# Attention's query and key stacks as two fp32r parts in 32-row quadrants, with the maximum's job first in each step

### What is the reference?

```python
xn = _layernorm(x)                       # x: (2, 1024, 256)
x = x + attention(xn) + ffn(xn)

def attention(x):                        # H, KVH, D = 32, 8, 8
    Q = (x @ Wq.T).reshape(b, s, H, D)
    K = (x @ Wk.T).reshape(b, s, KVH, D)
    V = (x @ Wv.T).reshape(b, s, KVH, D)
    Q, K = _apply_rope(Q, cos, sin), _apply_rope(K, cos, sin)
    K, V = jnp.repeat(K, 4, axis=2), jnp.repeat(V, 4, axis=2)
    scores = jnp.einsum('bqhd,bkhd->bhqk', Q, K) / math.sqrt(D)
    probs = jax.nn.softmax(scores, axis=-1)
    out = jnp.einsum('bhqk,bkhd->bqhd', probs, V).reshape(b, s, H * D)
    return out @ Wo.T

def ffn(xf):                             # E = 8 experts, top 2, F = 128, FS = 256
    shared = jax.nn.silu(xf @ shared_gate) * (xf @ shared_up) @ shared_down
    probs = jax.nn.softmax(xf @ router_w, axis=-1)
    topk_vals, topk_ids = jax.lax.top_k(probs, TOP_K)
    combine = zeros.at[arange(N)[:, None], topk_ids].add(topk_vals)
    gated = jax.nn.silu(jnp.einsum('nd,edf->enf', xf, w_gate))
    up = jnp.einsum('nd,edf->enf', xf, w_up)
    y = jnp.einsum('enf,efd->end', gated * up, w_down)
    return shared + jnp.einsum('ne,end->nd', combine, y)
```

### Which lines change?

The stacks are made of two fp32r parts (high and the rest), three pairs of them, so that 26 rows hold one stack and four stacks fit the array in quadrants of 32 rows; eight stacks are two sets, the second filled through DRAM. Maxima are split into two parts. The spreading weights are built on the chip by GpSimd, not loaded. All ten gate/up blocks stand in the job list: the lead has twelve halves, one ahead of each maximum, which are six blocks, the two plain ones first; the other four stand among the steps, one in each of the first four groups. In each step the maximum's job comes ahead of the score's. The values matmuls of the later tokens follow the spreading of the queries.

```diff
-QPART = (0, 0, 0, 1, 2, 1)
-KPART = (2, 1, 0, 0, 0, 1)
+QUADS = 2
+IN_QUAD = KV // QUADS
+SQ = P // IN_QUAD
+MR = 2
+QPART = (0, 0, 1)
+KPART = (1, 0, 0)
 NP = len(QPART)
 SR = NP * D
-MR = 3
-SH = P // 2
-PAIRS = KV // 2
 ROWS_USED = MR + SR
...
-LOGIT_BANK, Q_BANK, V_BANK, K_BANK = 0, 1, 6, COLLECT
+PLAIN = 2
+
+LOGIT_BANK, Q_BANK, V_BANK, K_BANK = 0, 1, 1, COLLECT
 TURN_BANK = [2, 3, 4, 5]
 Q_SPREAD = [2, 3, 4, 5]
-K_SPREAD = [0, 1, 6, 7]
-PLAIN = 2
-PLAIN_BANK = [1, 2]
+K_SPREAD = [6, 7, 2, 3]
...
+def place_of(v):
+
+    return v // 4, v // 2 % 2, v % 2
+
+
+def group(v, e):
+
+    quad, _, h = place_of(v)
+    return quad * IN_QUAD + h * 2 + e
+
+
 def build_jobs():
 
-    jobs = []
-    ffn = PLAIN
+    jobs = [("half", 0)]
     for m in range(LEAD):
         jobs.append(("max", m))
         if m == UNITS + 1:
             jobs.append(("turn", 0))
         if m == 2:
             jobs.append(("comb", 0))
-        if m % 2 == 1 and ffn < FT:
-            jobs.append(("ffn", ffn))
-            ffn += 1
+        if m + 1 < LEAD:
+            jobs.append(("half", m + 1))
+    ffn = LEAD // 2
     for i in range(STEPS + LAG):
+        if LEAD + i < MAXIMA:
+            jobs.append(("max", LEAD + i))
         if i < STEPS:
             jobs.append(("score", i))
         if i % KT == TURN_AT and i // KT + 1 < KV:
             jobs.append(("turn", i // KT + 1))
-        if LEAD + i < MAXIMA:
-            jobs.append(("max", LEAD + i))
         if i >= LAG:
             jobs.append(("values", i - LAG))
-        if i % KT == KT // 2 and ffn < FT:
-            jobs.append(("ffn", ffn))
+        if i % KT == KT // 2 - 1 and ffn < FT:
+            jobs += [("half", 2 * ffn), ("half", 2 * ffn + 1)]
             ffn += 1
     return jobs + [("out", t) for t in range(OT)]
 
 
 JOBS = build_jobs()
-WIDTH = {"max": 2, "score": 2, "values": 0, "turn": 1, "ffn": 1, "out": 1, "comb": 1}
+WIDTH = {"max": 2, "score": 2, "values": 0, "turn": 1, "half": 1, "out": 1, "comb": 1}
 OWNER, PLACE = [], {}
-for job in JOBS:
+for kind, n in JOBS:
+    if kind == "half" and n % 2:
+        continue
+    job = ("ffn", n // 2) if kind == "half" else (kind, n)
     PLACE[job] = len(OWNER)
-    OWNER += [job] * WIDTH[job[0]]
+    OWNER += [job] * WIDTH[kind]
 
 
...
-        q_stacks = nc.dram_tensor("q_stacks", (P, NP, 2, OWN), BF16).ap()
-        k_stacks = nc.dram_tensor("k_stacks", (P, NP, 2, CW), BF16).ap()
+        q_stacks = nc.dram_tensor("q_stacks", (P, NP, 2, OWN), F32).ap()
+        k_stacks = nc.dram_tensor("k_stacks", (P, NP, 2, CW), F32).ap()
...
-        parts = sb("parts", [P, 2, 3, BLK], BF16)
-        q_stack = sb("q_stack", [P, PAIRS, 2, 2, OWN], BF16)
-        k_stack = sb("k_stack", [P, PAIRS, S], BF16)
+        parts = sb("parts", [P, 2, 2, BLK], F32R)
+        q_stack = sb("q_stack", [P, QUADS, 2, 2, OWN], F32R)
+        k_stack = sb("k_stack", [P, QUADS, S], F32R)
+        spread = sb("spread", [P, 2, 2, 2, P], F32R)
...
-            def load_q(p):
-                for e in range(2):
-                    sp.dma_start(q_stack[e * SH + MR:e * SH + ROWS_USED, p, :, :, :].rearrange("r t a s -> r (t a) s"),
-                                 rows_of(q_stacks, 2 * p + e, 0, REP)).then_inc(q_in[p], 16)
-
-            def load_k(p):
+                return by_block[:, g * SR:(g + 1) * SR, :].rearrange("c r s -> r c s")
+
+            def load_q():
+                for e in range(IN_QUAD):
+                    to = q_stack[e * SQ + MR:e * SQ + ROWS_USED, 1, :, :, :].bitcast(F32)
+                    sp.dma_start(to.rearrange("r t a s -> r (t a) s"), rows_of(q_stacks, IN_QUAD + e)).then_inc(q_in, 16)
+
+            def load_k():
                 for half in range(2):
-                    for e in range(2):
-                        to = k_stack[e * SH + MR:e * SH + ROWS_USED, p, half * BLK:(half + 1) * BLK]
+                    for e in range(IN_QUAD):
+                        to = k_stack[e * SQ + MR:e * SQ + ROWS_USED, 1, half * BLK:(half + 1) * BLK].bitcast(F32)
                         sp.dma_start(to.rearrange("r (c s) -> r c s", s=CW),
-                                     rows_of(k_stacks, 2 * p + e, half * BLK // CW, (half + 1) * BLK // CW)
-                                     ).then_inc(k_in[p][half], 16)
-
-            for part in range(3):
-                store_parts(0, part)
-            for part in range(3):
-                store_parts(1, part)
-            sp.wait_ge(filled, 3)
-            sp.wait_ge(q_filled, 1)
-            sp.wait_ge(stored[0], 16 * 3)
-            load_q(1)
-            sp.wait_ge(stored[1], 16 * 3)
-            load_k(1)
-
+                                     rows_of(k_stacks, IN_QUAD + e)[:, half * BLK // CW:(half + 1) * BLK // CW, :]
+                                     ).then_inc(k_in[half], 16)
+
+            for r in range(2):
+                for part in range(2):
+                    store_parts(r, part)
+            sp.wait_ge(filled, 4)
             sp.wait_ge(comb_kept, 1)
             sp.dma_start(weights_by_expert.rearrange("e (t p) -> (e t) p", p=P), combT[:, :]).then_inc(comb_stored, 16)
+            sp.wait_ge(stored[0], 16 * 2)
+            load_q()
+            sp.wait_ge(stored[1], 16 * 2)
+            load_k()
             sp.wait_ge(comb_stored, 16)
             sp.dma_start(mix[:, :, :], weights_by_expert.unsqueeze(0).to_broadcast((P, EXP, OWN))).then_inc(mix_in, 16)
-            for p in range(2, PAIRS):
-                load_q(p)
-                load_k(p)
...
+            def spread_ones(r, part, b):
+
+                js = [j for j in range(NP) if (QPART, KPART)[r][j] == part]
+                to = spread[:, r, part, b, :].rearrange("p (e c) -> p e c", e=IN_QUAD)[:, :, MR:ROWS_USED]
+                to = to.rearrange("p e (d j b) -> p e d j b", d=HALF, j=NP)[:, :, :, js[0]:js[-1] + 1, b]
+                ones = rep[:, 0:IN_QUAD * HALF].rearrange("p (e d) -> p e d", e=IN_QUAD)
+                pool.tensor_copy(to, ones.unsqueeze(3).to_broadcast((P, IN_QUAD, HALF, len(js)))).then_inc(spread_set, 1)
+
+            for r in range(2):
+                for part in range(2):
+                    for b in range(2):
+                        spread_ones(r, part, b)
+            pool.memset(neg_parts[:, :, :, :].bitcast(F32), 0.0).then_inc(filled, 1)
+            pool.memset(q_stack[:, 1, :, :, :].bitcast(F32), 0.0).then_inc(filled, 1)
+            pool.memset(k_stack[:, 1, :].bitcast(F32), 1.0).then_inc(filled, 1)
 
...
-            def split_maxima(g):
-
-                neg, rest, part = neg_max[:, g % 2, :, :], neg_rest[:, g % 2, :, :], neg_parts[:, g % 2, :, :, 0:MR]
-                pool.wait_ge(neg_ready, g + 1)
-                if g >= 2:
-                    pool.wait_ge(rows_ready, g - 1)
-                if g == 0:
+            def split_maxima(v):
+
+                h = v % 2
+                own = neg_parts[:, h, :, h * 2 * SQ:(h + 1) * 2 * SQ].rearrange("p r (e c) -> p r e c", e=2)
+                pool.wait_ge(neg_ready, v + 1)
+                if v >= 2:
+                    pool.wait_ge(rows_ready, v - 1)
+                if v == 0:
                     pool.wait_ge(filled, 2)
-                link(pool.tensor_copy(part[:, :, :, 0], neg))
-                link(pool.tensor_tensor(rest, neg, part[:, :, :, 0], ALU.subtract))
-                link(pool.tensor_copy(part[:, :, :, 1], rest))
-                pool.tensor_tensor(part[:, :, :, 2], rest, part[:, :, :, 1], ALU.subtract).then_inc(neg_split, 1)
+                link(pool.tensor_copy(own[:, :, :, 0], neg_max[:, h, :, :]))
+                pool.tensor_tensor(own[:, :, :, 1], neg_max[:, h, :, :], own[:, :, :, 0].bitcast(F32), ALU.subtract
+                                   ).then_inc(neg_split, 1)
 
...
-                if part == 0:
-                    pe.wait_ge(spread_in, 16)
-                pe.wait_ge([part1, part2, part3][part], r + 1)
+                pe.wait_ge((high_part, low_part)[part], r + 1)
                 for b in range(2):
                     for c in range(CHUNKS):
                         rows = slice(c * KV * HALF, (c + 1) * KV * HALF)
-                        last = nc.tensor.matmul(pb((Q_SPREAD, K_SPREAD)[r][c])[:, 0:CW], spread_w[rows, r, part, b, :],
+                        last = nc.tensor.matmul(pb((Q_SPREAD, K_SPREAD)[r][c])[:, 0:CW], spread[rows, r, part, b, :],
                                                 parts[rows, r, part, b * CW:(b + 1) * CW],
-                                                start=(part == 0 and b == 0), stop=(part == 2 and b == 1))
-                if part == 2:
+                                                start=(part == 0 and b == 0), stop=(part == 1 and b == 1))
+                if part == 1:
                     last.then_inc((q_spread, k_spread)[r], 1)
-
-            def gate_up_plain(m):
-                pe.wait_ge(w_gu_in[m], 16)
-                for w in range(2):
-                    for k in range(KE):
```

(180 more changed lines are left out.)

213 lines of the change are left out of this document (93 added, 120 removed).

### What does the profiler show before the change?

One profiled execution on the slowest core, in us unless ns is written; L12 is line 12 of the kernel. 1 busy time (PEld: TensorE's weight loads), 2 busy tenths in 40 slices (PEclk: granted clock), 3 DMA queues, 4 the chain that ended last, 5 costly groups with the idle time before them and its releaser, 6 DMA issues.

```text
span 149.6 us, 2926 instructions; the slowest of 8 cores (142.3 to 149.6 us)
## 1 busy us (share of the span) xinstructions
PE 130.9 (88%) x1134; PEld 62.6 (42%) x1134; DVE 106.0 (71%) x157; ACT 96.2 (64%) x145; POOL 66.5 (44%) x105
## 2 busy tenths in 40 slices
PE   6854789967997879989989999999989999999992
PEld 2243638935584723423522322322323322323991
DVE  5438728512899689589669979989989986371562
ACT  3033650153964577789698898889988989996000
POOL 8100000845661992892894591760896922000000
PEclk9999555579999999999999999999999999999999
DMA  5899991740009990001001001001201001011102
GB/s 87 105 308 330 316 340 57 246 105 0 0 4 338 197 360 21 4 0 37 0 4 35 0 4 35 0 0 39 70 0 39 0 0 37 4 35 53 41 16 70
DMA packets 9741, 12.49 MB, mean 83 GB/s; under 512 B 1136, under 2 KB 7040, under 8 KB 9472
## 3 DMA queue, kind: packets, MB, share of 16 engines
q1 hardware_dynamic: 9296, 11.84, 26.0%
q10 hardware_dynamic: 432, 0.47, 1.4%
HBM read 9.41 MB, written 2.89 MB: 82 GB/s over the span
## 4 chain that ended last, share of the span: by engine, by line
PE 60%; ACT 18%; issue 7%; DMA 7%; DVE 5%; SPq 1%; ACTq 1%; POOL 1%
PE psum L955 17%; ACT probs L587 10%; PE psum L904 9%; PE psum L928 9%; DMA res<-x 7%; PE psum L940 6%; PE psum L978 5%; PE psum L861 4%; PE psum L832 4%; DVE unit_max L733 3%; ACT q_stack L579 3%; PE psum L819 2%; PE psum L797 2%; ACT gu L554 1%; ACT gate L553 1%
## 5 line engine op out<-in xcount | busy, mean ns | idle before, releaser
L733 DVE TENSOR_REDUCE unit_max<-psum 128x2 f32<-128x1024 f32 (+1 forms) x75 | 76.3, 1062 | 11.1 <-PE psum L904 10.7
L587 ACT ACTIVATE probs<-psum 128x1024 f32<-128x1024 f32 (+1 forms) x73 | 64.2, 922 | 7.2 <-PE psum L928 6.4
L955 PE MATMUL psum<-probs,v_aug 128*32 128x256 f32 x512 | 40.7, 391 | 0.5 <-ACT probs L587 0.3
L904 PE MATMUL psum<-k_stack,q_stack 51*128 51x512 bf16 x128 | 29.4, 380 | 4.7 <-ACT probs L587 3.5
L928 PE MATMUL psum<-q_stack,k_stack 51*128 51x512 bf16 x128 | 25.2, 386 | 0.2
L955 PEld LDWEIGHTS psum<-probs,v_aug 128*32 128x32 f32 x512 | 10.1, 108 | 18.1 <-issue 14.2
L928 PEld LDWEIGHTS psum<-q_stack,k_stack 51*128 51x128 bf16 x128 | 6.3, 92 | 25.5 <-issue 14.4
L904 PEld LDWEIGHTS psum<-k_stack,q_stack 51*128 51x128 bf16 x128 | 8.8, 94 | 15.8 <-ACT probs L587 11.8
L425 POOL CAST neg_parts<-neg_max 128x8 bf16<-128x8 f32 x8 | 1.7, 218 | 28.7 <-DVE neg_max L740 28.7
L409 POOL TENSOR_TENSOR w_gu_low<-gu,w_gu_high 128x512 fp32r<-128x512 f32 x8 | 10.0, 1282 | 2.8 <-ACT w_gu_high L558 2.8
L553 ACT ACTIVATE gate<-psum 128x256 f32<-128x256 f32 x10 | 3.8, 383 | 10.5 <-PE psum L940 7.4
(11 more groups left out here) (100 smaller groups left out, 162.0 us busy)
## 6 DMA issues: line engine op xcount, KB each, us to landing
gu<-wgu SPq DMA_DIRECT2D x10, 256.0 KB, 8.6
w_dn<-wdn SPq DMA_DIRECT2D x1, 1280.0 KB, 6.6
res<-x SPq DMA_DIRECT2D x4, 256.0 KB, 8.8
xn<-weights_by_expert SPq DMA_DIRECT2D x1, 1024.0 KB, 5.3
heads_out<-heads SPq DMA_DIRECT2D x8, 128.0 KB, 1.7
q_stack<-q_stacks SPq DMA_DIRECT2D x6, 96.0 KB, 3.8
k_stack<-k_stacks SPq DMA_DIRECT2D x12, 48.0 KB, 3.3
spread_all<-spread SPq DMA_DIRECT2D x1, 384.5 KB, 7.5
```

The costliest lines, as they stand in the source:

```text
L587: act.activation(probs[:, i % PSLOTS, part * BLK:(part + n) * BLK], psum[:, bank:bank + n, :].rearrange("p b n -> p (b n)"), ACT.Exp, scal ...
L733: nc.vector.tensor_reduce(unit_max[:, g % 2, a * OT + qt, part:part + n, kh], psum[:, bank:bank + n, :], AX.X, ALU.max).then_inc(max_done, 1)
L904: last = nc.tensor.matmul(pb((PLACE["max", m] + e) % RING), q_stack[rows, p, t, a, qt * P:(qt + 1) * P], k_stack[rows, p, kh * BLK:(kh + 1 ...
L955: last = nc.tensor.matmul(pb(COLLECT)[h * VW:(h + 1) * VW, 0:OWN], v_aug[:, v // 2 * 2 + e, kt, :], probs[:, i % PSLOTS, h * OWN:(h + 1) * ...
```

### What were the times without the change?

| | before |
|---|---|
| time, median of 3 runs | 147.81 us |
| span of the profiled execution, slowest core | 149.6 us |
| its other cores | 142.3 to 145.1 us |
| TensorE matmul busy | 130.9 us (88%) |
| VectorE busy | 106.0 us (71%) |
| ScalarE busy | 96.2 us (64%) |
| GpSimd busy | 66.5 us (44%) |
| granted clock, mean of that core | 0.943 |

### What did the forecast say?

VectorE's 1.22 us was taken to bound a step, TensorE having about 0.1 us of room. Opening -5.5 and blocks +3.3 gave -2.2; order -2 and loads +2 left 147.8 - 2.2 = 145.6 us; predicted 145.5 us, range 140 to 152.

### Faster or slower?

The edit cost 27.9% of the run time.

The kernel after took 192.23 us (188.42 to 209.64, 4 runs), the one before 148.09 us in the same session. Over the runs in which no core was disturbed the ratio is 1.279, with a 95% interval of 1.271 to 1.288, that is 40 us and more. The profiled execution took 188.42 us, with spans of 182.5 to 186.6 us on the eight cores and mean granted clocks of 0.753 to 0.785 (0.943 to 1.000 before).

What follows compares the result with a forecast made beforehand.

Steps and rivals of the forecast that it cites:

- The opening: Before the first maximum: moving two plain gate/up blocks (3.53 and 1.99 us) into the lead brings it 5.5 us earlier.
- The gate/up blocks in the steps: Among the score steps: two more split gate/up blocks land there at 1.64 us each, adding 3.3 us.
- The order of the jobs: In the steps: with the maximum first, it no longer queues behind a waiting score, gaining 2 us over eight groups.
- The weight loads: In the steps: fp32r loads take 190 ns against 94 ns in bf16; 2 us charged for the turns.
- a rival of 7 us: Both pairs of a step expose longer loads: 1.31 against 1.2 us, 7 us over 64 steps, near 152 us; slower: 0.28.
- The other fear: In the score steps: a pair's two fp32r matmuls might not run side by side, ending later still than 152 us.

### Why was the prediction wrong?

I forecast 145.5 us (140 to 152) by weighing a shorter opening against longer steps, all at full clock. The kernel took 192.23 us.

**The main cause: TensorE halts once, drops to half clock, and its steps on 26 rows don't bring the clock back for some 70 us.** The halt is 5.7 us long at about 99 us, while GpSimd weighs the experts ahead of splitting the maxima of group 4 that TensorE waits for. With the weighing moved behind that split, and nothing else changed ahead of it, the kernel took 157.0 to 157.9 us in the two shortest of four executions: some 31 us of the increase are the halt and what follows from it. The spans of the slowest cores in the two traces differ by 30.6 us: from the turn behind the halt to the end of the last exponential 68.7 us became 45.1 us (23.6 us of half clock), and the turn itself, counted from the first maximum, came 4.7 us sooner. Of the 2.3 us left, 1.6 are a later start of the first maximum and 0.7 lie behind the last exponential. The 10 us by which 157 us still exceed the 147.5 us of the kernel before come from longer steps at full clock, with the gain of the opening taken off; they are told under the weight loads below.

**Both halves of the cause are needed.** The bf16 kernel before, given a halt of 8.3 us at the same place, took 157.1 us: half clock for 6 us of steps, then full. With its score and maximum matmuls cut to the first 26 rows of each stack, still bf16, and the same halt of 8.3 us, it took 184.5 us, at half clock on all cores from the halt until the steps ended. So fewer rows at work are enough to keep the clock down; neither fp32r nor four quadrants are needed for it. Whether it is the number of rows or the number of 32-row strips that hold them (one for each stack here, two before) stays open. The Trainium skill, "TensorE: Matmul & The Clock Gate", section "What's actually happening", states that the throttled level is the default and that activity releases it. The traces agree as far as the default goes: the clock fell to 0.50 in each of the long halts here (5.7 and 8.3 us). That a TensorE busy 100% of the time stayed at 0.50 with 26 rows at work and was back at full clock with 51 is what the two bf16 runs show.

**The step that failed: the fourth gate/up block among the steps was charged as 1.64 us of TensorE's time, and the wait that hangs on it at nothing.** The sum had two more blocks for 3.3 us and nothing besides. I didn't follow what comes after the block at step 27: its hidden part on GpSimd, the weighing of the experts (5.5 us in the kernel before), and only then the split of group 4, whose turn stands at step 30. In the kernel before the weighing was done about 4 us before the maxima of group 4 were there; the late block used up that slack and 5.7 us more. What this term cost was not 3.3 us but 3.3 us and some 31 us. And I had taken half clock in the opening of the kernel before for a thing of the opening, so that the whole sum was worked out at full clock.

**The opening:** forecast 5.5 us earlier. The first maximum came 7.5 us earlier on the slowest core (37.86 to 30.33 us), but only about 4.3 us earlier in the median over the eight cores (31.7 to 27.4 us). The mechanism is right. The size came from a core whose first plain block ran at half clock: its 3.53 us are 1.80 us on the seven other cores, so that the two blocks were worth 3.8 us there and not 5.5.

**The gate/up blocks in the steps:** forecast 3.3 us for two more. They took 1.61 to 1.63 us each at full clock, as forecast for TensorE's own time; the one that began at half clock took 2.1 us.

**The order of the jobs:** forecast 2 us of gain. With the score put first again in the kernel without the halt, a core took 150.4 us against 151.9 us at an equal mean clock (0.977 and 0.978). The maximum did get past the waiting score at the turn of a group, but within the steps the score then waits for a bank that VectorE has not read: steps of 1.23 and 1.58 us in turn. The gain was given back, and about 1 us more.

**The weight loads:** forecast 2 us, with a rival of 7 us and an end near 152 us. Both are too small. Without the halt, a core at a mean clock of 0.978 took 151.9 us, and a core of the kernel before at 0.976 took 144.5 us. The first maximum came 6.9 us earlier on that one; the lead took 1.6 us more (17.7 against 16.1 us); from the first exponential to the last it took 13.1 us more (96.3 against 83.2 us), of which 3.3 us are the two blocks. The 9.8 us left are 0.15 us a step, and hold what the order of the jobs cost. At full clock a load takes 0.18 us where bf16 took 0.09, and the two pairs of a step start 0.33 to 0.34 us apart where they had 0.22, while bf16 on 26 rows kept the old rate. So the rival named in the prediction, longer steps at full clock, came true and somewhat larger, and the kernel without the halt took 157 us and not 152. That the load makes the distance, rather than something else in fp32r, is argued from the rows and was not tested. The Trainium skill, the same page, "Weight-path perf modes — Fast Weight Load (FWL) and DoubleRow", states that the fast load comes on for 128 weights of a type that is not FP32; the loads here (0.09 us in bf16, 0.18 us in fp32r) agree if fp32r counts as FP32. The other fear, that the two fp32r matmuls of a pair would not run side by side, was unfounded: a pair of 512 columns each takes 0.33 us start to start, and one after the other would need an estimated 0.48 us, from the 0.12 us by which the 256-column fp32r matmuls of a gate/up block start apart.

### What carries over to other kernels?

Before moving a job, follow its results through every engine's own order to the next thing TensorE waits for; the 4 us of slack behind the weighing stood in the trace of GpSimd, and no count of TensorE's time shows them. Packing a contraction into fewer rows saved no time in a matmul, and here it took away what gives full clock back after a halt: behind the same halt, half clock was over after 6 us of steps with 51 rows and lasted to the end of the steps with 26. Work on all rows behind a halt may help, but a block of 12 such matmuls did so on only half of the cores. Where a trace shows a stretch at half clock with TensorE busy, look at what ran just before it and at the rows of what runs in it.

### What I had not expected of the hardware

- Half clock lasted some 70 us with TensorE 100% busy, and on every core. On the slowest core it ended at 174 us in the kernel after, in the last values blocks, which follow each other without a score between them (24 instructions in a row over 128 rows).
- The early dip behaves alike: on the slowest core of the kernel after the clock fell at 48 us, stayed at 0.50 through steps, and was back at 0.96 between 55 and 56 us, in the middle of a gate/up block on all rows. A core of the kernel before, whose clock fell at 49 us, had it back at 52.7 us in the steps alone. With the weighing moved and the score first, two cores went through a whole gate/up block at 0.50 and had full clock back only in the next, 23 us after the fall.
- Twelve matmuls on 128 rows put in behind the halt, 2.8 to 2.9 us at half clock, lifted the clock on four cores of eight. What told the cores apart wasn't found.
- Halts are not the only way down: with the weighing moved and the score first, one core fell to 0.50 at 95 us with TensorE busy 0.86 us or more of each of the five microseconds before, and stayed there past 150 us.
- Rows have no price at full clock: bf16 steps on 26 and on 51 rows both passed 284 instructions in 30 us.
